# Interleaving gathers with accumulating scatters, and two sets of buffers in the last two stages of a graph network

**Profile.** One profiled execution on the slowest core, in us unless ns is written; L12 is line 12 of the kernel. 1 busy time (PEld: TensorE's weight loads), 2 busy tenths in 40 slices (PEclk: granted clock), 3 DMA queues, 4 the chain that ended last, 5 costly groups with the idle time before them and its releaser, 6 DMA issues. The chain is left out here.

```text
span 6004.9 us, 89299 instructions
## 1 busy us (share of the span) xinstructions
PE 4181.5 (70%) x25979; PEld 3413.2 (57%) x25979; DVE 3982.6 (66%) x12437; ACT 3729.3 (62%) x9030; POOL 3340.4 (56%) x2430
## 2 busy tenths in 40 slices
PE   2777777688888865777777877777878487742222
PEld 2666666577777753666666666666656366632211
DVE  5888888577777756888888776666767477631111
ACT  3777777589888864666676676767867454420000
POOL 4666666022267517777777245555555355557777
PEclk9888888799999985787787888888989777765555
DMA  5777787156577642444444344444545498843332
GB/s 131 213 208 201 205 213 191 52 152 173 153 168 163 159 144 66 115 114 118 107 114 125 101 120 113 113 100 114 126 100 119 100 240 224 218 128 79 78 80 71
DMA packets 710632, 826.75 MB, mean 138 GB/s; under 512 B 215123, under 2 KB 551197, under 8 KB 710148
## 3 DMA queue, kind: packets, MB, share of 16 engines
q1 hardware_dynamic: 478706, 707.58, 42.9%
q0 software_dynamic: 230944, 113.34, 10.8%
q10 hardware_dynamic: 498, 0.11, 0.0%
HBM read 450.88 MB, written 371.83 MB: 137 GB/s over the span
## 5 line engine op out<-in xcount | busy, mean ns | idle before, releaser
L1737 POOL DMA_INDIRECT back_sums<-D_bs,D_idx x200 | 405.2, 2026 | 523.9 <-DMA back_sums<-D_bs,D_idx 476.1
L711 POOL DMA_INDIRECT slot_of<-slot_v,once_i x200 | 252.0, 1260 | 419.8 <-DMA slot_of<-slot_v,once_i 360.6
L509 ACT ACTIVATE D_h<-xl,D_off,D_sm 125x128 f32<-125x128 f32 x1200 | 478.5, 496 | 0.6 <-DVE D_off L491 0.5
L711 POOL DMA_INDIRECT out<-E_x4S,E_outs x200 | 291.7, 1459 | 284.6 <-DVE E_x4S L1994 157.5
L799 PE MATMUL F_carry<-F_pu,run_ends 125*9 125x129 f32 x400 | 88.8, 415 | 419.2 <-DMA F_pu<-proj,slot_s 419.2
L2068 DVE TENSOR_SCALAR F_rc<-F_run_total 125x8 f32<-125x8 f32 x25 | 4.8, 191 | 540.8 <-ACT F_run_total L842 540.8
L706 POOL DMA_INDIRECT slot_s<-slot_of,src_i x200 | 320.6, 1603 | 62.0 <-issue 60.7
L706 POOL DMA_INDIRECT C_pu<-proj,slot_s x200 | 254.4, 1272 | 177.4 <-DVE C_run_kept L1581 123.4
L509 ACT ACTIVATE A_h<-A_xg,shift,scale 125x128 f32<-125x128 f32 x800 | 318.1, 482 | 55.4 <-PE A_gram L521 31.6
L706 POOL DMA_INDIRECT A_xu<-x,src_i x200 | 251.3, 1257 | 154.5 <-DVE A_a0S L1041 97.5
L706 POOL DMA_INDIRECT A_xv<-x,dst_i x200 | 243.6, 1218 | 164.2 <-issue 160.1
(11 more groups left out here) (435 smaller groups left out, 14634.4 us busy)
## 6 DMA issues: line engine op xcount, KB each, us to landing
A_xg<-x SPq DMA_DIRECT2D x100, 448.0 KB
back_sums<-A_zero SPq DMA_DIRECT2D x50, 451.5 KB
D_x<-x SPq DMA_DIRECT2D x50, 448.0 KB
out<-D_final SPq DMA_DIRECT2D x50, 448.0 KB
A_drow<-dst_row SPq DMA_DIRECT2D x25, 492.2 KB
A_srow<-src_row SPq DMA_DIRECT2D x25, 488.3 KB
D_srow<-src_row SPq DMA_DIRECT2D x25, 488.3 KB
E_backD<-back_sums SPq DMA_DIRECT2D x25, 451.5 KB
```

The source lines that it names most:

```text
L509: ins = AC.activation(h[:, j, 0:C], self.u[k].x[:, j, :], ACT.Relu, scale=scale[:, j:j + 1], bias=shift[:, j:j + 1])
L711: return GP.indirect_dma_start(out=table, out_offset=bass.IndirectOffsetOnAxis(ap=index, axis=0), in_=of, in_offset=None, bounds_check=lim ...
L1737: GP.indirect_dma_start(out=back[:, :], in_=bs[:, n, :], in_offset=None, compute_op=ALU.add, out_offset=bass.IndirectOffsetOnAxis(ap=colum ...
```

**Starting point.**

| what | value |
|---|---|
| median of 3 runs | 6038.9 us (6037.28 to 6055.85) |
| profiled execution, time and span | 6006.64 us, 6004.9 us |
| TensorE, VectorE busy | 4181.5 us (70%), 3982.6 us (66%) |
| ScalarE, GpSimd busy | 3729.3 us (62%), 3340.4 us (56%) |

**Task.**

```python
def layer3(feat, W):                       # h = relu(layernorm(x)) goes in
    fwd = mean_aggregate(feat, src, dst)   # mean over incoming edges
    bwd = mean_aggregate(feat, dst, src)   # mean over outgoing edges: the "back sums"
    return relu(concatenate((feat, fwd, bwd), axis=1) @ W.T)
def layer4(feat):
    agg = segment_sum(feat[src], dst); cnt = segment_sum(1, dst)
    return (agg / maximum(cnt, 1)) @ W_l.T + b_l + feat @ W_r.T
# x = x + layer(relu(layernorm(x))) for each of the four layers
```

**Modification.** In stage D, GpSimd's order within a block goes from eight gathers in a row and four pairs of adds to two gathers, a pair of adds, two gathers, and so on; the places of the other engines' steps are set anew (the lists of SyncE, VectorE and ScalarE are left out below). The gathered rows of D keep one buffer. In stage E the loaded tensors and the tile `x4` have two buffers and semaphores, picked by the block's parity, and the loads are issued one block earlier. In stage F the gathered rows have two buffers.

```diff
 class Runs:
-            self.V, self.width, self.drow, self.s_row = V, width, drow, s_row
+            self.V, self.width, self.drow, self.s_row = V if isinstance(V, list) else [V], width, drow, s_row
...
+        def values(self, i):
+            return self.V[i % len(self.V)]
...
 # stage D, GpSimd: sources(0..3), add_back(0..3)
-                     places=(0.56, 0.69, 0.81, 0.94, 2.19, 2.31, 2.44, 3.06))
+                     places=(0.06, 0.31, 0.56, 0.81, 1.19, 1.44, 1.69, 1.94))
...
 # stage D, TensorE: products of the ticks, then carry, sums(0), sums(1), sums(2), targets, backs
-                     places=(0.07, 0.02, 0.25, 0.16, 0.43, 0.34, 0.52, 0.48, 0.66, 0.57, 0.8, 0.7, 0.89, 0.84,
-                             0.98, 0.93, 0.11, 0.3, 0.39, 0.61, 0.2, 0.75))
+                     places=(0.89, 0.84, 1.02, 0.93, 1.34, 1.16, 1.43, 1.39, 1.52, 1.48, 1.61, 1.57, 1.7, 1.66,
+                             1.8, 1.75, 0.98, 1.11, 1.2, 1.25, 1.07, 1.3))
...
 # stage E
-        x2b = {k: tile("x2" + k, [P, J, C]) for k in "DS"}
-        selfb = {k: tile("self" + k, [P, J, C]) for k in "DS"}
-        backb = {k: tile("back" + k, [P, J, CW]) for k in "DS"}
+        x2b = {k: [tile(f"x2{k}{n}", [P, J, C]) for n in range(2)] for k in "DS"}
+        selfb = {k: [tile(f"self{k}{n}", [P, J, C]) for n in range(2)] for k in "DS"}
+        backb = {k: [tile(f"back{k}{n}", [P, J, CW]) for n in range(2)] for k in "DS"}
...
-        x4b = {k: tile("x4" + k, [P, J, C]) for k in "DS"}
+        x4b = {k: [tile(f"x4{k}{n}", [P, J, C]) for n in range(2)] for k in "DS"}
...
-                    wait_sp(sp, s_x3[k], START + i)
-                    split_load(sp, x2b[k], own(x2t[k], i), s_in[k])
+                    b = i % 2
+                    wait_sp(sp, s_x3[k], i + (START - 1))
+                    split_load(sp, x2b[k][b], own(x2t[k], i), s_in[k][b])
...
-            pipeline(sp, st.period, [(-4, 1, load("D", 0)), (-2, 1, load("S", E)), (4, 2, store("D", 0)), (6, 2, store("S", E))])
+            pipeline(sp, st.period, [(-8, 1, load("D", 0)), (-6, 1, load("S", E)), (4, 2, store("D", 0)), (6, 2, store("S", E))])
...
-                        v.wait_ge(s_out, FIRST + i * (16 * J))
+                        v.wait_ge(s_out[i % 2], FIRST + i // 2 * (16 * J))
...
 # stage F
-        pu_all = tile("pu", [P + 1, J, CW])
-        pu = pu_all[0:P]
+        pu = [tile(f"pu{n}", [P + 1, J, CW]) for n in range(2)]
...
-                if i > 0:
-                    wait_sw(pool, runs.s_sum, START + i * runs.n)
+                if i >= 2:
+                    wait_sw(pool, runs.s_sum, START + (i - 1) * runs.n)
                 for j in range(J):
-                    gather(pu[:, j, 0:C], proj3[:, :], column(slot_s, i, j)).then_inc(s_pu, 16)
+                    gather(pu[i % 2][0:P, j, 0:C], proj3[:, :], column(slot_s, i, j)).then_inc(s_pu[i % 2], 16)
```

More of the change, by code:

```diff
@@ L798, in carry @@
             for j in range(J):
-                PE_.matmul(out_, ends[:, j * R:(j + 1) * R], self.V[0:P, j, :], start=j == 0, stop=False)
+                PE_.matmul(out_, ends[:, j * R:(j + 1) * R], self.values(i)[0:P, j, :], start=j == 0, stop=False)
             PE_.matmul(out_, goes_on[:, i * R:(i + 1) * R], self.kept[:, :], start=False, stop=True).then_inc(self.s_carry, 1)
@@ L809, in move_carry @@
             wait_sp(sp, self.s_kept, START + i + 1)
-            sp.dma_start(self.V[P:P + 1, :, :], self.kept[0:J, :]).then_inc(self.s_tail, 16)
+            sp.dma_start(self.values(i)[P:P + 1, :, :], self.kept[0:J, :]).then_inc(self.s_tail, 16)
         def moved(self, eng, i):
@@ L832, in do @@
                         to = self.bank(g)[:, j - self.groups[g][0], :]
-                        ins = PE_.matmul(to, self.S[0:P + 1, j, :], self.V[:, j, :], start=True, stop=True)
+                        ins = PE_.matmul(to, self.S[0:P + 1, j, :], self.values(i)[:, j, :], start=True, stop=True)
                     ins.then_inc(self.s_sum, 1)
@@ L1771, in _ @@
                      + [load_indices, load_self, store_sum, load_rows, load_targets, runs.move_carry],
-                     places=(1.45, 2.55, 2.25, 2.85, 0.95, 2.05, 3.15, 1.35, 0.75, 1.65))
+                     places=(1.55, 2.25, 1.35, 2.85, 1.05, 1.65, 2.75, 1.15, 0.95, 1.45))
             for s_ in (*s_fin, s_sst):
@@ L1829, in _ @@
                      + [same_source, finish, mask],
-                     places=(0.98, 0.89, 1.28, 1.11, 1.02, 1.37, 1.24, 1.15, 1.46, 1.59, 1.5, 1.41, 1.72, 1.63,
-                             1.54, 1.85, 1.76, 1.67, 1.93, 2.07, 1.33, 1.8, 1.2))
+                     places=(0.85, 0.76, 1.11, 1.02, 0.89, 1.28, 1.15, 1.07, 1.37, 1.5, 1.41, 1.33, 1.67, 1.54,
+                             1.46, 1.72, 1.63, 1.59, 1.8, 1.93, 1.24, 2.2, 0.98))
         @block.scalar
@@ L1860, in _ @@
                                                   runs.keep_sums(2), keep_back(0), keep_back(1, 2)],
-                     places=(0.95, 0.88, 0.81, 1.12, 0.98, 0.91, 1.22, 1.16, 1.02, 1.36, 1.26, 1.5, 1.4, 1.33,
-                             1.64, 1.53, 1.47, 1.74, 1.67, 1.6, 1.84, 1.78, 1.43, 1.09, 1.19, 1.29, 1.57, 1.71,
-                             2.05))
+                     places=(0.74, 0.67, 0.57, 0.84, 0.78, 0.71, 1.05, 0.91, 0.81, 1.26, 1.12, 1.36, 1.29,
+                             1.22, 1.47, 1.4, 1.33, 1.53, 1.5, 1.43, 1.64, 1.6, 0.98, 0.88, 0.95, 1.02, 1.16,
+                             1.09, 1.19))
         @block.tensor
@@ L1907, in gnn_program @@
         sem = lambda n: sem_of(ctx, "E_" + n)
-        x2b = {k: tile("x2" + k, [P, J, C]) for k in "DS"}
-        selfb = {k: tile("self" + k, [P, J, C]) for k in "DS"}
-        backb = {k: tile("back" + k, [P, J, CW]) for k in "DS"}
+        x2b = {k: [tile(f"x2{k}{n}", [P, J, C]) for n in range(2)] for k in "DS"}
+        selfb = {k: [tile(f"self{k}{n}", [P, J, C]) for n in range(2)] for k in "DS"}
+        backb = {k: [tile(f"back{k}{n}", [P, J, CW]) for n in range(2)] for k in "DS"}
         x3b = {k: tile("x3" + k, [P, J, C]) for k in "DS"}
-        x4b = {k: tile("x4" + k, [P, J, C]) for k in "DS"}
+        x4b = {k: [tile(f"x4{k}{n}", [P, J, C]) for n in range(2)] for k in "DS"}
         pj = {k: tile("proj" + k, [P, J, C]) for k in "DS"}
         rc8 = {k: tile("rc8" + k, [P, J]) for k in "DS"}
-        s_in = {k: sem("loaded_" + k) for k in "DS"}
+        s_in = {k: [sem(f"loaded_{k}{n}") for n in range(2)] for k in "DS"}
         s_x3 = {k: sem("x3_ready_" + k) for k in "DS"}
         s_pst = {k: sem("stored_proj_" + k) for k in "DS"}
-        s_xst = sem("stored_x4_D")
+        s_xst = [sem(f"stored_x4_D{n}") for n in range(2)]
         outs, far = tile("outs", [P, T], i32), tile("far", [P, T])
-        s_idx, s_out = sem("places_ready"), dma_sem(ctx, "E_rows_written")
+        s_idx, s_out = sem("places_ready"), [dma_sem(ctx, f"E_rows_written{n}") for n in range(2)]
         units = [Unit(k + "3", x3b[k], [("l3", None, "A"), ("r3", bias3["l3"], "D")],
@@ L1937, in put @@
                 for j in range(J):
-                    scatter(out[:, :], column(outs, i, j), x4b["S"][:, j, :], N - 1).then_inc(s_out, 16)
+                    scatter(out[:, :], column(outs, i, j), x4b["S"][i % 2][:, j, :], N - 1).then_inc(s_out[i % 2], 16)
             pipeline(pool, 1, [(0, 0, put)])
-            pool.wait_ge(s_out, FIRST + 16 * T)
+            for n in range(2):
+                pool.wait_ge(s_out[n], FIRST + (EIT + 1 - n) // 2 * (16 * J))
         @block.sync
@@ L1945, in do @@
                 def do(sp, i):
-                    wait_sp(sp, s_x3[k], START + i)
-                    split_load(sp, x2b[k], own(x2t[k], i), s_in[k])
-                    split_load(sp, selfb[k], own(self2[k], i), s_in[k])
-                    split_load(sp, backb[k], rows(back, i, base), s_in[k])
+                    b = i % 2
+                    wait_sp(sp, s_x3[k], i + (START - 1))
+                    split_load(sp, x2b[k][b], own(x2t[k], i), s_in[k][b])
+                    split_load(sp, selfb[k][b], own(self2[k], i), s_in[k][b])
+                    split_load(sp, backb[k][b], rows(back, i, base), s_in[k][b])
                 return do
@@ L1957, in do @@
                     if k == "D":
-                        split_load(sp, own(x4[k], i), x4b[k], s_xst)
+                        split_load(sp, own(x4[k], i), x4b[k][i % 2], s_xst[i % 2])
                 return do
-            pipeline(sp, st.period, [(-4, 1, load("D", 0)), (-2, 1, load("S", E)), (4, 2, store("D", 0)), (6, 2, store("S", E))])
+            pipeline(sp, st.period, [(-8, 1, load("D", 0)), (-6, 1, load("S", E)), (4, 2, store("D", 0)), (6, 2, store("S", E))])
             for k in "DS":
                 sp.wait_ge(s_pst[k], START + 32 * EIT)
-            sp.wait_ge(s_xst, START + 32 * EIT)
+            for n in range(2):
+                sp.wait_ge(s_xst[n], START + (EIT + 1 - n) // 2 * 32)
         @block.vector
@@ L1970, in do @@
                     step = ch[k].start(v, i)
```

(26 more changed lines are left out.)

**Outcome.** The edit saved 3.6% of the run time.

The changed kernel takes 5823.1 us (5816.7 to 5830.7) against 6038.4 us: a ratio of 0.9637, 95% interval 0.9616 to 0.9659, or 215 us less. The profiled executions differ by 180.7 us in their spans (6004.9 and 5824.2 us): the profiled execution of the kernel before was 32 us faster than its median, so these traces can place 181 of the 215 us.

| stretch | before | after | difference |
|---|---|---|---|
| up to the first gather of D | 3466.2 us | 3467.7 us | +1.5 |
| D: first gather to start of the last add | 1289.6 us | 1160.7 us | -128.9 |
| E: from there to the first gather of F | 595.3 us | 567.6 us | -27.7 |
| F: first to last gather | 621.0 us | 594.1 us | -26.9 |

A forecast was written before the change was run, and what follows sets the result against it. The prediction took GpSimd to set the pace in D, with the single buffer limiting the gain, and E's DMA engines as already 87% busy. D 10 + E 35 + F 22 = 67 us less: 5972 us, range 5880 to 6075.

The forecast's parts named there:

- 10 us were forecast: Stage D (back-sum): the gain counted after the single buffer's cycle of 49 to 52 us a block, 10 us less.
- GpSimd sets the pace in D: Stage D: GpSimd's adds and gathers, busy and idle, 929.0 + 362.8 us, fill nearly the whole stage, about 50 us a block.
- 6.4 us a wait, of which gathers hide 3.3 us: Stage D: 74 landing waits of 6.4 us each; two gathers behind every pair leave some 3.2 us of each.
- 16 us from the last gather to the sums, so 49 to 52 us a block: Stage D, single buffer: 8 gathers (13.2), three pairs (13.8), remaining waits (6 to 9) and 16 us latency make a block.
- The terms of E and F: Stage E: second buffer removes VectorE's scatter wait, counted 35 us; stage F: GpSimd's wait for the buffer's release goes, 22 us.

**Why the prediction was wrong.**

**The outcome and its main cause.** The kernel went from 6038.4 to 5823.1 us, faster as forecast but by 215 us and not by 67 us, below the range. Some 129 of the 181 us between the two traces lie in stage D (1289.6 to 1160.7 us from its first gather to the start of its last add), where 10 us were forecast. The main cause is not the alternation of gathers and adds. It is the new order of the other engines, together with the last pair of a block's adds, which now comes one block earlier: with these and eight gathers in a row, stage D took 1159.3 us, the whole gain. In the kernel before, GpSimd set the pace, and a pair of adds took 6.4 us to land in the mean because SyncE's bulk loads and stores fell on most of them. In the new order, with the gathers in a row, that traffic falls between the last pair and the next adds, and a pair lands in 4.0 us. With the bulk traffic cut in the kernel before, and nothing else, GpSimd's waits for landings fell by 131.3 us and the stage by 130.9 us.

How the landing goes with the traffic: at a share of busy time of the DMA engines under 0.3 the waits of the kernel before took 3.9 us in the mean (27 waits), at a share above 0.6 they took 3.9 to 11.4 us, 7.9 in the mean (47 waits). The Trainium skill, "DMA: Bandwidth & Descriptors", section "Queues, rings and completion order", says that a DMA engine takes turns between its queue rows and drains a whole packet of one before it switches. The traces agree in direction, by these means; they do not show the packets' turns, and at one share of about 0.65 single waits differ by a factor of two (5.7 to 11.2 us).

**"GpSimd sets the pace in D": right for the kernel before, for another reason than the one given.** The prediction pointed to GpSimd's adds and gathers, busy and idle, filling the stage. Busy and idle time of any engine that works through the stage add up to the stage, and in the changed kernel they do so as well (1163.4 us). What shows the pace is what GpSimd waited for: 476.1 us for its own adds, and only 34 us for other engines. Cutting the traffic then shortened the stage by as much as the landing.

**"6.4 us a wait, of which gathers hide 3.3 us": the step that failed first.** The wait was taken as a constant of the add. It is a mean of short waits on quiet DMA engines and long ones under bulk traffic, and the change moved that traffic away from the adds. The new places of the other engines, which do most of this, carried no term of the sum.

**"16 us from the last gather to the sums, so 49 to 52 us a block": mis-sized both ways, and no longer the limit.** The 16 us stop soon after the first group of row sums. The buffer comes free only with the last group, and in that same block of the kernel before it ended at 4158.5, 25 us after the last gather (4133.5). So with the old order of the other engines the cycle is worse than forecast: with the alternation alone the kernel took 6295.8 us, 264 us slower than before, 62 us a block. In the new order it is shorter than forecast: 12.5 us from the last gather to the next block's first, 44.5 us for a block. One reason can be seen in the traces: ScalarE no longer stands behind a wait for the adds (256.3 us in D before, none in the changed kernel; 13.7 us in the block that was read, right ahead of keeping the carry), and the third group of sums follows the second after 0.6 us and not 8 us later. The single buffer does make GpSimd wait (208.4 us against 28.1 us), as forecast. But with a second buffer the stage took 1160.9 us, the same, so this wait is slack.

**The terms of E and F: right as far as the traces can size them.** 35 and 22 us were forecast, together 57 us; the traces show 27.7 and 26.9 us. In E the wait for the scatter went (90.6 us in the stretch that was read), and the DMA share rose from 0.87 to 0.93; in F the wait for the buffer of 21.9 us went. How near the sizes came is partly luck: in five further traces with the old stage E it took 602.6 to 623.8 us, against 595.3 us in the trace of the kernel before and 567.6 and 573.1 us in two with the new one. So E is worth 22 to 56 us, F by the same traces 23 to 33 us. Where the 34 us lie that the two traces don't show is not known.

**What stays open.** What sets the 1160 us now is not isolated. In the changed kernel ScalarE is busy 82% of stage D (954 of 1164 us) and waits otherwise for TensorE and VectorE, and but once, 19.8 us at the stage's start, for a DMA. This fits a limit by the fixed orders of these three engines; no run tested it. Four kernels with the new order (the changed one, its stage D alone, the same with eight gathers in a row, the changed one with two buffers for the gathered rows) took 1159.3 to 1161.7 us in D, which says that the limit lies outside GpSimd's order. That the run with less traffic also ends at 1158.7 us may be chance. Which of the new lists moves the traffic is open too: with SyncE's old list the stage took 1222.2 us, so about half of the gain without alternation hangs on that list, and only part of it is shown as landing. No run moved the last pair of adds alone.

**What to carry to other kernels.**

Before pricing a DMA's completion wait as a constant, lay its single waits beside the DMA share of the same stretches: here pairs of the same adds landed in 3.9 us or in 9.8 us. An engine's busy and idle time always fill the stage; whether it sets the pace is read from what its idle time waits for. When a change shows one engine's order and "only" moves the places of the rest, read the rest first; try each of the two alone. And a latency read from an in-order engine holds the waits that stood ahead of it in the old order, so it can't be carried into a new one whole; read it to the step that frees the buffer.

**What the runs showed of the hardware.**

Gathers between the pairs do not by themselves make an add land later. In one block of the changed kernel three pairs in a row had two gathers behind them; from the end of a pair's issue to the start of the next it took 8.3, 4.1 and 4.5 us, at DMA shares of 0.49, 0.34 and 0.55. Pairs without gathers between them waited 3.9 us at 0.24, with eight gathers in a row. So two of these landings were hidden but for a microsecond or so, and one was not; why the first of a block took longest was not isolated.

The carry products of stage D also ran faster after the change. These are the lines of the gathered rows' tile, kernel before and after (duration ns min/median/max, first and last start):

```profile
L799 PE MATMUL D_B<-D_fu,run_ends x400: 271/422/422, 3485.6 to 4686.5; 125*9 125x129 f32 x134
```

```profile
L803 PE MATMUL D_B<-D_fu,run_ends x400: 271/273/422, 3487.6 to 4591.7; 125*9 125x129 f32 x134
```

Before, TensorE had sat idle some 7 us ahead of them (162.3 us in 23 waits) and the stage's granted clock was 0.89; after, 13.7 us in 14 waits, and 0.95. The medians of 422 and 273 ns fit the two levels of its clock, 1.2 and 2.4 GHz. By these medians it shortens the carry by about 1.2 us a block (8 x 0.15 us, an estimate), which was in none of the sums.
